# Four segments of late tiles, interleaved roots, a product moved to ScalarE, and a quarter of the shared experts' units moved

## What was changed

There are four parts. The tables use the levels 8, 12 and 14 token tiles and so four segments, and 14 token tiles are worked beside the groups, two behind. The twelve small VectorE steps of the reciprocal roots are issued in turn with the norm statistics. The product of the carried output with its decay goes from one VectorE instruction to four on ScalarE. Shared units are left out at every fourth step of the mixer up to step 64; some later steps do two, and the rest are done beside the first groups behind the loop. Scratch tiles are placed anew, with waits that fit.

```diff
-    NA, NM = 8, 12
+    LEVELS = (8, 12, 14)
+    NA, NM = LEVELS[0], LEVELS[-1]
+    SEGS = len(LEVELS) + 1
...
-    TAIL_FROM = LAST_A + 5
+    TAIL_LEAD = 3
+    TAIL_FROM = LAST_A + TAIL_LEAD
     TAIL_BESIDE = min(NM, GROUPS - TAIL_FROM)
...
+    units = {i: 1 for i in range(LAG, LAST + NC) if i > NC or i % 4 != 3}
+    for i in range(NC + 3, min(ROUTED_AT[-1], NC + 13)):
+        if i not in ROUTED_AT:
+            units[i] = 2
+    unit_ends, units_so_far = {}, 0
+    for i in sorted(units):
+        units_so_far = min(units_so_far + units[i], NC + 4)
+        unit_ends[i] = units_so_far
     def shared_units(i):
-        return [i - LAG] if 0 <= i - LAG < NC + 4 else []
+        return range(unit_ends.get(i - 1, unit_ends.get(i - 2, 0)), unit_ends[i]) if i in unit_ends else []
+    def beside_group(gr):
+        return LAST + gr - GROUPS_IN_LOOP
...
             for m in range(picks_beside, NT):
-                if m == NM:
-                    all_returned(GROUPS)
+                if m in LEVELS:
+                    all_returned([*LASTS[1:], GROUPS - 1][LEVELS.index(m)] + 1)
                 pick(m)
...
             for gr in range(GROUPS_IN_LOOP, GROUPS):        # TensorE
+                shared_experts(beside_group(gr))
                 routed_group(gr)
...
+                c = i - 3                                     # ScalarE, behind the silu of z
+                if at(i, 3, NC) and c % CPB:
+                    on.wait_ge("y_out", c + 1)
+                    on.wait_ge("chunk_decays", 3 * steps_range(c) + 3)
+                    on.wait_ge("y_sum", kept_upto(c) - 1)
+                    for k in range(NH):
+                        e.activation(y_carried[:, k * HD:(k + 1) * HD], dve_ring.bank("out", c)[:, DI + k * HD:DI + (k + 1) * HD], ACT.Copy,
+                                     scale=into[:, c, k:k + 1]).then_inc(S["y_carried"])
...
                 if c % CPB:                                   # VectorE, gate_y
-                    on.wait_ge("chunk_decays", 3 * steps_range(c) + 3)
-                    e.tensor_tensor(heads(y_carried[:]), heads(bank[:, DI:2 * DI]), per_head(into[:, c, :]), ALU.mult).then_inc(S["y_carried"])
-                    yield
...
-                    on.wait_ge("hidden", AREA_UNITS)
+                    on.wait_ge("hidden", SLOTST_UNITS)
...
             def by_token(t):                                  # VectorE
-                for n, (t0, t1) in enumerate(TAIL_SETS[:SETS_BESIDE]):
-                    if t1 == t:
-                        roots(n, t0, t1)
+                scales = [roots(n, t0, t1) for n, (t0, t1) in enumerate(TAIL_SETS[:SETS_BESIDE]) if t1 == t]
+                if t == TAIL_BESIDE:
+                    in_turn(scales, iter(()))
+                    scales = []
...
-                    run(ln_stats(t, NT + t))
+                    in_turn([ln_stats(t, NT + t), *scales], iter(()))
```

More of the change, by code:

```diff
@@ L104, in mamba_moe @@
     EARLY_EXPERTS, EARLY_ROWS, EARLY_STEPS = 20, 23, 25
-    TABLE_EXPERTS, TABLE_ROWS = 27, 34
-    NA, NM = 8, 12
+    LEVELS = (8, 12, 14)
+    NA, NM = LEVELS[0], LEVELS[-1]
+    SEGS = len(LEVELS) + 1
     EARLY = (TOP_K * NA * 4 * P - NR * (P - 1)) // P // 8 * 8
     EARLY_GROUPS = EARLY // 4
-    LAST_A, LAST_M = (((TOP_K * n * 4 * P + NR * (P - 1)) // P - 1) // 4 for n in (NA, NM))
+    LASTS = [((TOP_K * n * 4 * P + NR * (P - 1)) // P - 1) // 4 for n in LEVELS]
+    LAST_A = LASTS[0]
+    TABLE_EXPERTS = 13 + 4 * SEGS + SEGS * (SEGS - 1) // 2
+    TABLE_ROWS = TABLE_EXPERTS + 7
     ROUTED_AT = [NC + 2, *range(NC + 3, NC + 13, 2), *range(NC + 13, LAST)]
     FILL_AT = EARLY_GROUPS - 2
-    TAIL_FROM = LAST_A + 5
+    TAIL_LEAD = 3
+    TAIL_FROM = LAST_A + TAIL_LEAD
     TAIL_BESIDE = min(NM, GROUPS - TAIL_FROM)
-    assert TAIL_FROM + NA >= LAST_M + 5
+    assert all(TAIL_FROM + n >= last + TAIL_LEAD for n, last in zip(LEVELS, LASTS[1:]))
     DT_PARTS = {-3: (STEPS[1], (NC - 8, NC)), **{i - 1: ((c0, c0 + 8),) for i, c0 in enumerate(reversed(range(STEPS[2][0], NC - 8, 8)))}}
@@ L211, in mamba_moe @@
     for gr in range(GROUPS_IN_LOOP, GROUPS):
+        act_uses += [("hidden", u) for u in shared_units(beside_group(gr)) if u < NC]
         if gr + 2 < GROUPS:
@@ L326, in mamba_moe, with units_of @@
         carve, used = carver(xT[:])
+        def units_of(n):
+            return 4 * -(-(used[0] + n) // W)
+        w1_now = [carve(HB * P) for _ in range(8)]
+        slotsT = [carve(W) for _ in range(3)]
+        SLOTST_UNITS = units_of(0)
+        OUT_UNITS = [units_of((b + 1) * W) for b in range(3)]
         slots_out = [carve(W) for _ in range(3)]
-        slotsT = [carve(W) for _ in range(3)]
-        w1_now = [carve(HB * P) for _ in range(8)]
         gexp = carve(NC * NR).rearrange("p (c r) -> p c r", c=NC)
-        AREA_UNITS = 4 * -(-used[0] // W)
+        GEXP_UNITS = units_of(0)
         carve, _ = carver(raw[:].rearrange("p k i -> p (k i)"))
@@ L353, in mamba_moe @@
         early_of, ceil_a = (sb(n, [P, NR]) for n in ("early_of", "ceil_a"))
-        seg_row, seg_len = (sb(n, [P, 3, NR]) for n in ("seg_row", "seg_len"))
+        seg_row, seg_len = (sb(n, [P, SEGS, NR]) for n in ("seg_row", "seg_len"))
         carve, _ = carver(raw[:].rearrange("p k i -> p (k i)"))
@@ L362, in mamba_moe @@
         carve, _ = carver(x_third[:].rearrange("p n i -> p (n i)"))
[L363 to L366, removed]
+        before = carve(SEGS * NR * NR).rearrange("p (s a b) -> p s a b", s=SEGS, a=NR)
+        seg_base, seg_end, seg_row0 = (carve(SEGS * NR).rearrange("p (s r) -> p s r", s=SEGS) for _ in range(3))
+        seg_sum = carve(SEGS)
         in_any, t_segment, t_wrap, t_row = (carve(8)[0:TP, :] for _ in range(4))
[L368 to L372, removed]
+        lower = y_carried[:, 0:NR * NR].rearrange("p (a b) -> p a b", a=NR)
+        carve, _ = carver(y_inside[:])
+        rows_flat, tiles_flat = (carve((SEGS - 1) * NR) for _ in range(2))
+        rows_all, tiles_all = (a.rearrange("p (s r) -> p s r", r=NR) for a in (rows_flat, tiles_flat))
+        is_past, is_in = (m[:].rearrange("p h i -> p (h i)")[0:TP, 0:8 * SEGS * NR].rearrange("p (n r) -> p n r", r=SEGS * NR) for m in mix)
         span = CPB * P
@@ L481, in sync_program @@
             picks_beside = min(NM, GROUPS - len(slots_in) - LAST_A)
-            assert LAST_A + NA >= LAST_M
+            assert all(LAST_A + n >= last for n, last in zip(LEVELS, LASTS[1:]))
             on.wait_ge("dispatched0", NA // 2 * 8 * 16)
@@ L746, in routed_group, with shared_experts @@
                 mm.then_inc(S["routed_down"])
+            def shared_experts(i):
+                for u in shared_units(i):
+                    if u >= 4:
+                        t, c4 = divmod(u - 4, 4)
+                        on.wait_ge("hidden_silu", 4 * t + 4)
+                        on.wait_ge("w2_loaded", 16)
+                        on.wait_ge("shared_added", t)
+                        on.wait_ge("dt_raw_added", 3)
+                        for n in range(NSH):
+                            e_no, k = divmod(n, HB)
+                            mm = e.matmul(down_bank[:, c4 * P:(c4 + 1) * P], hid[(4 * t + n) % NHID][:, c4 * P:(c4 + 1) * P], w2_shared[:, e_no, k, :],
+                                          start=(n == 0), stop=(n == NSH - 1))
+                        mm.then_inc(S["down"])
+                    if u < NC:
+                        t, n = divmod(u, 4)
+                        e_no, k = divmod(n, HB)
+                        on.wait_ge("w1_scaled", NE - NR)
+                        on.wait_ge("xnT_copied", t + 1)
+                        bank = act_bank("hidden", u)
+                        e.matmul(bank[:], w1_shared[:, e_no, k * P:(k + 1) * P], xnT[t], start=True, stop=True).then_inc(S["hidden"])
             dt_raws(*STEPS[0])
@@ L778, in tensor_program @@
                     tr.then_inc(S["gT"])
[L779 to L797, removed]
+                shared_experts(i)
                 c = i - 5
@@ L929, in by_token, with hidden_of_shared @@
                     normalise(s - 2, "x2")
+            def hidden_of_shared(i):
+                for u in shared_units(i):
+                    if u < NC:
+                        on.wait_ge("hidden", u + 1)
+                        was = u - NHID
+                        if was >= 0:
+                            on.wait_ge("down", 4 * (was // 4) + 4)
+                        on.wait_ge("dt_step", 3 * DT_CHAIN)
+                        e.activation(hid[u % NHID][:], act_ring.bank("hidden", u)[:], ACT.Silu).then_inc(S["hidden_silu"])
             dt_exp(0)
@@ L978, in scalar_program @@
                     e.activation(gT[c % 2][:].rearrange("p k i -> p (k i)"), act_ring.bank("gT", c)[:, 0:DI], ACT.Copy).then_inc(S["gT_copied"])
[L979 to L987, removed]
+                hidden_of_shared(i)
                 t = due(i, 11)
@@ L1290, in tables, with step, after @@
                 by_expert = expert_no.unsqueeze(1)
-                def step(made):
```

(123 more changed lines are left out.)

50 lines of the change are left out of this document (13 added, 37 removed).

## The program it belongs to

```python
zxbcdt = x @ in_proj_w; z, xBC, dt = split(zxbcdt)
xBC = silu(causal_conv4(xBC) + conv_b); x_part, B, C = split(xBC)
dt = softplus(dt + dt_bias); A = -exp(A_log)
state = state * exp(A * dt_t) + (x_t * dt_t) B_t ; y_t = state C_t      # scan over tokens
g = (y + x_part * D) * silu(z); g = g * rsqrt(mean(g**2) + EPS) * norm_w
x = layernorm(x + g @ out_proj_w)
gates = softmax(x @ router_w); top_v, top_i = top_k(gates, 2)           # renormalised
ffn(h, rw, W1, W2) = silu((h * rsqrt(mean(h*h) + RMS_EPS) * rw) @ W1) @ W2
x = layernorm(x + sum_over_top2(gate * ffn_routed(x)) + sum_over_shared(ffn(x)))
```

## The kernel as it stood

| what | value |
|---|---|
| median of 3 runs | 735.77 us (734.88 to 735.8) |
| profiled execution's own time | 738.2 us |
| its span | 736.4 us |
| TensorE (matmul) busy | 628.2 us (85%) |
| VectorE busy | 607.3 us (82%) |
| ScalarE busy | 445.4 us (60%) |
| GpSimd busy | 495.3 us (67%) |

### Its profile

The page is one execution under the profiler, slowest core; times in us unless marked ns, Lnnn a source line. Parts: engine busy times, 40 slices in busy tenths (PEclk is TensorE's granted clock), DMA queues, the critical chain, the costliest instruction groups (busy, mean ns, idle before and its releaser), DMA issues.

```text
span 736.4 us, 14780 instructions
## 1 busy us (share of the span) xinstructions
PE 628.2 (85%) x4299; PEld 534.6 (73%) x4299; DVE 607.3 (82%) x1817; ACT 445.4 (60%) x1225; POOL 495.3 (67%) x547
## 2 busy tenths in 40 slices
PE   5987688999999999999999999899997878867620
PEld 4676567778878778778778888788796878867610
DVE  4999979999999999999999998764835644588876
ACT  4785687787787777777786775354222312354637
POOL 1144455588778778777778778747777777777542
PEclk9999999999999999999999999999998999989755
DMA  8541111111111212112122110732433333667317
GB/s 318 203 130 43 31 53 37 58 58 52 62 53 61 64 48 65 49 62 61 46 68 59 51 51 23 245 109 80 109 92 95 104 99 111 179 186 206 103 57 264
DMA packets 62639, 70.76 MB, mean 96 GB/s; under 512 B 10335, under 2 KB 45285, under 8 KB 62304
## 3 DMA queue, kind: packets, MB, share of 16 engines
q1 hardware_dynamic: 52656, 52.79, 23.7%
q0 software_dynamic: 8608, 16.87, 6.7%
q10 hardware_dynamic: 1296, 0.16, 0.1%
HBM read 48.55 MB, written 23.01 MB: 97 GB/s over the span
## 4 chain that ended last, share of the span: by engine, by line
PE 37%; issue 14%; ACT 12%; POOL 11%; DVE 10%; DMA 4%; SPq 1%; POOLq 0%; DVEq 0%; ACTq 0%
POOL returned L597 9%; PE bank L797 5%; PE bank L855 5%; PE bank L788 4%; ACT x L904 4%; PE bank L804 2%; PE bank L842 2%; PE bank L852 2%; ACT rows L996 2%; PE bank L771 2%; PE bank L756 2%; POOL dispatched L656 2%; PE bank L859 2%; PE bank L723 2%; DMA returned<-xT,slots_in 2%
## 5 line engine op out<-in xcount | busy, mean ns | idle before, releaser
L597 POOL DMA_INDIRECT returned<-xT,slots_in x141 | 141.2, 1002 | 50.8 <-issue 42.2
L656 POOL DMA_INDIRECT dispatched<-rows,row_u x128 | 146.5, 1144 | 31.6 <-issue 31.4
L1112 DVE SCALAR_TENSOR_TENSOR xbcT_area<-raw,conv_w,xbcT_area 128x512 f32<-128x512 f32 x162 | 125.6, 776 | 3.2 <-ACT xbcT_area L970 3.1
L915 ACT ACTIVATE raw<-bank 128x512 f32<-128x512 f32 (+1 forms) x71 | 41.1, 590 | 88.5 <-PE bank L723 88.5
L723 PE MATMUL bank<-xT 128*128 128x128 f32 x564 | 76.8, 294 | 17.1 <-DVE xT L1382 15.9
L941 ACT ACTIVATE zs<-bank 128x256 f32<-128x256 f32 x64 | 24.3, 379 | 110.6 <-PE bank L756 110.6
L1120 DVE TENSOR_TENSOR_SCAN decay_area<-decay_area,ident_heads 128x512 f32<-128x512 f32 x64 | 88.6, 1384 | 0.0
L723 PEld LDWEIGHTS bank<-xT 128*128 128x128 f32 x564 | 72.1, 207 | 19.2 <-DVE xT L1382 14.8
L1393 DVE COPY xT<-bank 128x512 f32<-128x512 f32 (+1 forms) x36 | 24.4, 677 | 67.5 <-DMA returned<-xT,slots_in 47.7
L644 POOL TENSOR_TENSOR state_kept<-state,whole 128x256 f32<-128x256 f32 x56 | 46.8, 835 | 43.0 <-DVE state L1138 25.4
L743 PE MATMUL bank<-xbcT_area,raw 128*128 x564 | 74.3, 289 | 0.0
(11 more groups left out here) (233 smaller groups left out, 1515.5 us busy)
## 6 DMA issues: line engine op xcount, KB each, us to landing
decay_area<-decay_rows SPq DMA_DIRECT2D x64, 256.0 KB, 3.2
slots_in<-dispatched SPq DMA_DIRECT2D x141, 64.5 KB
hid<-returned SPq DMA_DIRECT2D x18, 256.0 KB, 3.6
xT<-xT_dram SPq DMA_DIRECT2D x8, 512.0 KB, 8.4
x<-x_dram SPq DMA_DIRECT2D x8, 512.0 KB, 7.5
out_dram<-x SPq DMA_DIRECT2D x16, 256.0 KB, 4.3
xT<-returned SPq DMA_DIRECT2D x14, 256.0 KB, 3.7
returned<-xT,slots_in POOLq DMA_INDIRECT x141
```

Of the source, the lines that this page charges most:

```text
L597: e.indirect_dma_start(returned, bass.IndirectOffsetOnAxis(ap=slots_in[sb_][:, n, D:ROW].bitcast(U32), axis=0), slots_out[b][:, n * P:(n + ...
L656: e.indirect_dma_start(dispatched, bass.IndirectOffsetOnAxis(ap=row_u[t % 2][:, m:m + 1], axis=0), rows[t % 3][:, k, c4, :], None).then_in ...
L1112: e.scalar_tensor_tensor(o, r[:, n:n + W], conv_w[:, k, TAPS - 1 - n:TAPS - n], o, ALU.mult, ALU.add).then_inc(S["conv"])
```

## On the chip

The kernel now needs 4.7% more time.

The changed kernel takes 770.75 us (median of 8 runs, 768.22 to 774.43) against 735.79 us before: a ratio of 1.047, 95% interval 1.0445 to 1.0496. It is 35 us slower, where 725.5 us was predicted.

A forecast was written before the change was run, and what follows sets the result against it. TensorE and VectorE were taken to bound the mixer at 7.1 us a chunk. From 735.8 us, 5 us net came off there and 5 us net at the end, giving 725.8 us; predicted 725.5 us, range 715 to 735.

The forecast's parts named there:

- The step that failed: Mixer: ScalarE's waits, 1.7 us a chunk, just hold the carried product at 1.25 us a chunk; 2 us taken off.
- The way to slower: Mixer: ScalarE hands the product over late, VectorE waits 0.3 us a chunk over 64 chunks, 740 us; slower overall: chance 0.13.
- A second step: Mixer: TensorE bounds it with VectorE; twelve shared units leave, five return right behind, seven save 0.85 us each, 6 us.
- the seven units: Shared units moved from the mixer to behind the loop, where scatters set the pace and TensorE idles 3 us in 20.
- The end: Behind the last scatter: two token tiles wait instead of four, saving 7 us, with 2 us back as VectorE work: 5 net.
- The gain in the first 16 chunks: Start of the mixer, chunks without shared units: VectorE's relief from the carried product gives 3 us.

## Afterwards

### Why the prediction was wrong

**The main cause is ScalarE's time.** The product of the carried output with its decay, moved from VectorE to four instructions on ScalarE, makes the kernel 25 to 31 us slower: with it back on VectorE and all else as changed the kernel took 739.45 us, not 770.75, and the product moved alone in the old kernel took it from 737.25 to 762.58 us. With the product on VectorE and four copies that nothing reads in its old place on ScalarE, the kernel took 765.32 us and the mixer ended at 493.6 instead of 470.3 us. So 23 of the 31 us that the mixer's end moves are reached by work alone. The copies hold ScalarE somewhat longer than the product does, 0.95 against 0.79 us a chunk from the first start to the start of what follows; scaled by that, the product's own share would be 19 us, an estimate. The order of the instructions is the second part: VectorE's sum, which needs the product, stands ahead of the mix, which TensorE waits for; with the sum behind the mix the mixer ended 13.2 us earlier, at 487.9 us. Part of that can be TensorE's clock, granted at 0.96 between 200 and 440 us in the changed kernel and at 1.00 with the sum behind the mix. The clock is not the main cause: with the product moved alone it was 1.00 as well, and the mixer ended 27.2 us later than before. The relief of VectorE (0.4 us a chunk) pays something back, as the kernel with the sum behind the mix ends the mixer 5.7 us before the one with the copies. How much of these 5.7 us is the relief and how much ScalarE's shorter work wasn't taken apart.

**The step that failed: ScalarE's waits of 1.7 us a chunk were taken as just enough for the product, and its cost was put at 2 us.** Moved alone, the product cost 25 us. In the kernel before ScalarE was busy for 75% of the mixer and waited 59 us of 240 for TensorE's z matmul. That was read as room, and it is so only in part, as behind a heavy step there was hardly any. Between 60 and 460 us ScalarE waited for z in 43 of 44 ordinary steps, but in only 2 of the 13 steps behind a heavy one, in which it also normalises a token tile. And four copies in each chunk, 53 us of ScalarE in all, shortened its waits for z by 22.5 us only (114.0 to 91.5 us), while the mixer's end moved by 23.3 us. The reason is read from the orders and the waits: each engine works in a fixed order, the z matmul stands behind the output matmul in TensorE's, and all that TensorE hands to ScalarE goes through three banks. So added work comes out as lateness of what stands behind it. With the copies TensorE's wait for ScalarE to empty the transposed chunk rose from 0.6 to 9.0 us, and VectorE's wait for the output projection from 3.2 to 14.2 us. Half the product's time on ScalarE (one instruction of 0.47 us) and the sum behind the mix ended the mixer at 473.3 us, against 487.9 us with four instructions: the loss is 3.0 us for 0.47 us a chunk and 17.6 us for 0.92 us, both against 470.3 us with the product on VectorE.

**The way to slower was named with a wrong size, and it is the smaller part.** It was that ScalarE hands the product over late behind its heavy step, at 0.3 us a chunk and 740 us in all. VectorE waited 57.7 us for it, 1 us a chunk. Yet with the sum behind the mix, which takes the mix out from behind this wait, the kernel still took 760.53 us. The four instructions themselves took less than said, 0.92 us a chunk and not 1.25.

**A second step failed: TensorE, busy for all of 20 us, was taken to bound the mixer together with VectorE, so that each unit removed would pay.** Twelve shared units out of the mixer, at 0.85 us each, were to bring about 10 us there, of which 6 would last. They ended the mixer 2.1 us earlier (470.3 against 472.4 us), while TensorE's busy time between 200 and 440 us fell from 234.5 to 222.8 us and its waits for VectorE's mix (40 to 470 us) rose from 12.5 to 31.0 us: it waited instead. VectorE, busy for 227.7 to 231 of the same 240 us, kept the pace. The Trainium skill, page "Perfetto Trace Analysis", section "Identifying the Most-Contended Engine", says that matmul busy time is no good measure for TensorE, as its matmuls are pipelined, and that the busy share of weight loads is one. By that rule TensorE had room in the mixer (190.6 of 240 us, 79%), and the measured 2.1 us agree. The same section calls the busy share of ScalarE a fair measure of how close it is to its peak. Here that share was 75%, and 0.92 us more in a chunk of 7.1 us still did not fit, so by this case's runs whether work fits has to be read from the order and the waits as well.

**Behind the loop, the seven units were not free.** They lengthened the time from the first to the last scatter by about 3 us, at most 5: it is 222.8 us without them and 225.5 to 227.7 us in five kernels with them. Moving a quarter of the units made no gain in all: with the product on VectorE and four segments the kernel took 739.45 us with the units moved and 738.67 us without.

**The end: the gain was there, its price was larger.** Two token tiles fewer behind the last scatter were to save 7 us and cost 2. With four segments and the interleaved roots alone, the time behind the last scatter fell by 6.3 us, from 24.9 to 18.6 us, and the time between the scatters rose by 5.0 us, from 217.8 to 222.8, as VectorE, busy for over 17 us in 20 there, has the two tiles' work instead. This kernel took 738.67 against 737.25 us, ratio 1.0016 (0.9992 to 1.0041). One row was misread on the way: the 4.74 us taken as one tile's ScalarE time are twelve normalisations, three tiles' worth, and a tile costs 2.7 us (1.17 and 1.54). The forecast of 7 us follows without it, from 15.4 us for four tiles.

**The gain in the first 16 chunks never came.** They have no shared units, and VectorE's relief was to bring 3 us there. Between 80 and 120 us VectorE was busy for 31.4 us after the change against 35.9 before, but it waited instead: the gated product of the sixteenth chunk started at 149.7 us, against 145.2 before.

### What to carry to other kernels

A busy share below 100% is not all room, where an engine works in order inside a ring of few buffers: ask what the idle time waits for, whether it is there in the heaviest step, and what stands behind the new work in the engine's order. An added load without any reader is a cheap way to price this before a real one is moved: here it showed 23 us. Work moved out of a tail onto an engine that paces the stage before it is paid for there.

### What the runs showed of the hardware that was not expected

Four scaled copies of 64 columns out of PSUM, back to back on ScalarE, showed 320 ns each but took 0.92 us together, 0.23 us each: instructions overlap, and the mean of one times the count (1.28 us) is too much. The next instruction started 0.79 us after the first of the four. One over all 256 columns took 0.47 us, half as long for the same data. ScalarE's copies of a tile in SBUF were no cheaper: 336 ns each and 1.05 us for four.

A longer record was not always a slower engine. With the four products on ScalarE, its squares behind them showed 493 ns each between 200 and 440 us, against 453 before, and its copies of the gated chunk 459 against 419. But between the starts of the same neighbours nothing changed: the squares started 0.66 us behind the instruction ahead of them in both kernels (239.20 behind 238.54 us after, 249.89 behind 249.23 before). Why the records are longer stays open.
